# Softmax sums of wide attention moved from two engines to VectorE, two heads per add, with two buffers

## What was changed

All adds go to VectorE. One instruction now adds two heads (128 x 1024 elements), so there are two a step: one after each maximum. `sums` gets two buffers by unit, so a unit's first add waits for the sum matmul of the unit before the last. The matmul of the sums, the inversion, the scaling and the output matmul come two steps later.

```diff
--- before.py
+++ after.py
@@ -850,7 +850,7 @@
     SLOTS = 3
     S_BANK, S_BANKS = 2, 4
     O_BANK = 6
-    SUM_STEP, INVERT_STEP, SCALE_STEP, Y_STEP = 2, 5, 7, 9
+    SUM_STEP, INVERT_STEP, SCALE_STEP, Y_STEP = 4, 7, 9, 11
     with ExitStack() as ctx:
         def sb(n, shape, dt=F32):
             return ctx.enter_context(nc.sbuf_tensor(f"{name}_{n}", shape, dt))
@@ -868,7 +868,7 @@
         max_parts = sb("max_parts", [P, 32], F16)
         max_rows = sb("max_rows", [32, 2, P], F16)
         m_rows = sb("m_rows", [P, 2, 2, CW], F16)
-        sums = sb("sums", [P, 4, CW])
+        sums = sb("sums", [P, 2, 4, CW])
         sum_sb = sb("sum_sb", [P, CW])
         sums_t = sb("sums_t", [P, 16])
         inverse = sb("inverse", [P, 16])
@@ -887,7 +887,6 @@
         rows_in = sem("rows_in")
         pv_done = sem("pv_done")
         dve_added = sem("dve_added")
-        pool_added = sem("pool_added")
         o_copied = sem("o_copied")
         sums_in = sem("sums_in")
         inverse_ready = sem("inverse_ready")
@@ -1014,10 +1013,9 @@
 
             def sum_up(u):
                 pe.wait_ge(dve_added, adds_through(u * TT + TT - 1))
-                pe.wait_ge(pool_added, adds_through(u * TT + TT - 1))
                 claim(("sum", u, 0))
                 for j in range(4):
-                    mm = nc.tensor.matmul(psum[32 * j:32 * j + 32, bank(("sum", u, 0)), :], ones[:, :], sums[:, j, :],
+                    mm = nc.tensor.matmul(psum[32 * j:32 * j + 32, bank(("sum", u, 0)), :], ones[:, :], sums[:, u % 2, j, :],
                                           start=True, stop=True)
                 mm.then_inc(ring_ready, 1)
 
@@ -1095,7 +1093,6 @@
                             act.wait_ge(pv_done, old + 1)
                             last = old + 1 if old % TT == 0 else old
                             act.wait_ge(dve_added, adds_through(last))
-                            act.wait_ge(pool_added, adds_through(last))
                         nc.scalar.activation(probs[:, 4 * (s % SLOTS) + j, :], psum[:, bank(("score", s, j)), :],
                                              ACT.Exp, scale=exp_scale).then_inc(ring_taken, 1)
                 p = s + OFF
@@ -1110,19 +1107,6 @@
             copy_sums(UNITS - 1)
             copy_y(UNITS - 1)
 
-        def add_up(eng, engine, s, j, added):
-
-            u, kt = s // TT, s % TT
-            if kt == 0:
-                return
-            if kt == 1 and u:
-                eng.wait_ge(ring_ready, entry["sum", u - 1, 0] + 1)
-            eng.wait_ge(ring_taken, entry["score", s, j] + 1)
-            if kt > 1:
-                eng.wait_ge(added, adds_through(s - 1) - 1 + j % 2)
-            before = probs[:, 4 * ((s - 1) % SLOTS) + j, :] if kt == 1 else sums[:, j, :]
-            engine.tensor_tensor(sums[:, j, :], before, probs[:, 4 * (s % SLOTS) + j, :], ALU.add).then_inc(added, 1)
-
         @block.vector
         def _(dve):
             def take_max(p, j0):
@@ -1144,6 +1128,22 @@
                 nc.vector.scalar_tensor_tensor(max_parts[:, 16:32], neg_max[:, :], 1.0 / MAX_UNIT,
                                                max_parts[:, 0:16], ALU.mult, ALU.subtract).then_inc(parts_ready, 1)
 
+            def add_up(s, j):
+
+                u, kt = s // TT, s % TT
+                if kt == 0:
+                    return
+                if kt == 1 and u > 1:
+                    dve.wait_ge(ring_ready, entry["sum", u - 2, 0] + 1)
+                dve.wait_ge(ring_taken, entry["score", s, j + 1] + 1)
+                if kt > 1:
+                    dve.wait_ge(dve_added, adds_through(s - 1) - 1 + j // 2)
+                at = 4 * ((s - 1) % SLOTS) + j
+                before = probs[:, at:at + 2, :] if kt == 1 else sums[:, u % 2, j:j + 2, :]
+                at = 4 * (s % SLOTS) + j
+                nc.vector.tensor_tensor(sums[:, u % 2, j:j + 2, :], before, probs[:, at:at + 2, :],
+                                        ALU.add).then_inc(dve_added, 1)
+
             def invert(u):
                 dve.wait_ge(sums_in, 16 * (u + 1))
                 after(dve, inverse_out, 16 * u)
@@ -1153,12 +1153,14 @@
                 s = p - OFF
                 if p < STEPS:
                     take_max(p, 0)
+                if 1 <= s <= STEPS:
+                    add_up(s - 1, 0)
+                if p < STEPS:
                     take_max(p, 2)
                     if p % TT == TT - 1:
                         split_max(p // TT)
                 if 1 <= s <= STEPS:
-                    for j in (0, 1):
-                        add_up(dve, nc.vector, s - 1, j, dve_added)
+                    add_up(s - 1, 2)
                 if TT < s < STEPS and s % TT == INVERT_STEP:
                     invert(s // TT - 1)
             invert(UNITS - 1)
@@ -1182,8 +1184,6 @@
             nc.gpsimd.memset(ones[:, :], 1.0).then_inc(consts_set, 1)
             nc.gpsimd.memset(m_rows[:, :, :, :], 0.0).then_inc(consts_set, 1)
             for s in range(STEPS):
-                for j in (2, 3):
-                    add_up(pool, nc.gpsimd, s, j, pool_added)
                 if s > TT and s % TT == SCALE_STEP:
                     scale_out(s // TT - 1)
                 if s > TT and s % TT == Y_STEP + 1:
```

## What the kernel has to compute

```python
# layer 2 attention, H, KV, DH = 16, 4, 64, x already normalised
q = rope(x @ Wq)            # 16 heads of 64
k = rope(x @ Wk); v = x @ Wv # 4 heads of 64, each used by 4 query heads
attn = softmax(q @ k.T / sqrt(64))   # 2048 x 2048 for each of 16 heads
y = concat(attn @ v) @ Wo
```

## Where the time went without the edit

| | before |
|---|---|
| time, median of 3 runs | 4624.51 us (4617.83 to 4628.22) |
| the profiled execution: its time, its span | 4616.47 us, 4614.7 us |
| busy over the span: PE, DVE, ACT, POOL | 84%, 75%, 59%, 24% |
| first and last start of a wide maximum | 1771.1 us, 3215.8 us |
| 2400 to 2600 us: PE, DVE, ACT, POOL busy | 186.54, 156.65, 89.52, 98.32 us |
| the same: granted clock | 1.00 |

### One profiled run, no edit

How to read it: one execution, slowest core, us unless ns; L and a number is a source line. 1 busy time by engine, 2 the same in 40 slices (tenths; PEclk the granted TensorE clock), 3 DMA queues, 4 the chain that set the end, 5 groups by cost and what they waited for, 6 DMA issues and landing times. The chain is left out here.

```text
span 4614.7 us, 76234 instructions
## 1 busy us (share of the span) xinstructions
PE 3865.6 (84%) x30202; PEld 1343.2 (29%) x30202; DVE 3446.1 (75%) x3641; ACT 2700.8 (59%) x4915; POOL 1111.2 (24%) x802
## 2 busy tenths in 40 slices
PE   5888894678888776899999999999789688888687
PEld 2222222222222232233333333333244222222332
DVE  5999974399999346777777777778521399999288
ACT  2999992259999621344444444444433279999455
POOL 1000000100000033345545554555511100000055
PEclk6999997779999987999999999999989789999899
DMA  2000000110000010000000000000020200000030
GB/s 62 2 5 4 2 4 4 50 26 4 2 5 5 8 48 6 1 6 10 6 6 6 10 6 6 7 9 6 10 80 31 45 6 5 4 2 5 4 80 30
DMA packets 54342, 71.31 MB, mean 15 GB/s; under 512 B 20176, under 2 KB 32097, under 8 KB 53345
## 3 DMA queue, kind: packets, MB, share of 16 engines
q1 hardware_dynamic: 54000, 66.58, 5.4%
HBM read 55.41 MB, written 8.00 MB: 14 GB/s over the span
## 5 line engine op out<-in xcount | busy, mean ns | idle before, releaser
L625 DVE TENSOR_REDUCE att_tile_max<-psum 128x2 f32<-128x1024 f32 x1536 | 1745.4, 1212 | 66.3 <-PE psum L487 66.0
L607 ACT ACTIVATE att_probs<-psum 128x512 f32<-128x512 f32 x3072 | 1630.4, 597 | 109.6 <-PE psum L499 73.2
L1099 ACT ACTIVATE att_probs<-psum,exp_scale 128x512 f32<-128x512 f32 x1024 | 619.5, 688 | 679.4 <-PE psum L994 631.0
L518 PE MATMUL psum<-att_probs,v_ext 128*32 128x256 f32 x12288 | 983.0, 392 | 29.2 <-ACT att_o_sb L592 29.2
L1131 DVE TENSOR_REDUCE att_tile_max<-psum 128x2 f32<-128x1024 f32 x512 | 624.2, 1219 | 328.9 <-PE psum L975 328.9
L487 PE MATMUL psum<-k_all,q_all 24*128 24x512 f16 x3072 | 626.8, 405 | 211.1 <-DVE att_tile_max L625 185.5
L1124 POOL TENSOR_TENSOR att_sums<-att_sums,att_probs 128x512 f32<-128x512 f32 x448 | 616.7, 1399 | 445.4 <-ACT att_probs L1099 445.3
L499 PE MATMUL psum<-q_all,k_all 26*128 26x512 f16 x3072 | 675.3, 387 | 3.8
L1124 DVE TENSOR_TENSOR att_sums<-att_sums,att_probs 128x512 f32<-128x512 f32 x448 | 500.2, 1157 | 6.2 <-ACT att_probs L1099 6.2
L1011 PE MATMUL psum<-att_probs,att_v_all 128*64 128x512 f32 x2048 | 495.4, 605 | 0.0
L663 POOL TENSOR_TENSOR att_o_sb<-att_o_sb,att_inverse_all 128x512 f32<-128x512 f32 x48 | 59.5, 1272 | 1574.9 <-DMA att_inverse_all<-inv 1574.9
(11 more groups left out here) (330 smaller groups left out, 3473.4 us busy)
## 6 DMA issues: line engine op xcount, KB each, us to landing
moe_gate<-gates_dram SPq DMA_DIRECT2D x64, 256.0 KB, 3.3
att_inverse_all<-inv SPq DMA_DIRECT2D x64, 128.0 KB, 2.9
moe_w<-in_l_w SPq DMA_DIRECT2D x24, 256.0 KB, 6.0
k_all<-k SPq DMA_DIRECT2D x36, 96.0 KB
q_all<-q SPq DMA_DIRECT2D x36, 96.0 KB
k<-proj_parts SPq DMA_DIRECT2D x12, 256.0 KB
q<-proj_parts SPq DMA_DIRECT2D x12, 256.0 KB
att_inverse_all<-inv SPq DMA_DIRECT2D x48, 64.0 KB
```

The source lines that it names most:

```text
L518: mm = nc.tensor.matmul(psum[32 * j:32 * j + 32, O_BANK, at], v_ext[:, kt, 4 * g + j, :], probs[:, 4 * (s % SLOTS) + j, at], start=kt == 0 ...
L607: nc.scalar.activation(probs[:, 4 * (s % SLOTS) + j, :], psum[:, bank(("score", s, j)), :], ACT.Exp, scale=float(8 ** -0.5) / HALF_SCALE * ...
L625: nc.vector.tensor_reduce(tile_max[:, (p // TT) % 2, j0:j0 + 2, i // CH, i % CH], psum[:, 2 * (n % 2):2 * (n % 2) + 2, :], AX.X, ALU.max). ...
L1099: nc.scalar.activation(probs[:, 4 * (s % SLOTS) + j, :], psum[:, bank(("score", s, j)), :], ACT.Exp, scale=exp_scale).then_inc(ring_taken, 1)
```

## Forecast, written ahead of the run

The prediction took a closed loop between VectorE and TensorE as the bound. 237 steps going from 5.70 to 5.19 us save 121 us, less a few for imperfect overlap: 114 us less, so 4510 us, range 4488 to 4548.

## Measured

Run time went down by 2.5%.

| | before | after |
|---|---|---|
| time, median | 4621.17 us (4616.5 to 4628.22, 4 runs) | 4505.45 us (4503.4 to 4513.8, 4 runs) |
| span of the profiled execution | 4614.7 us | 4504.5 us |
| steps with both maxima and adds, from the stage's trace | 1866 to 3217 us: 1351 us | 1868 to 3102 us: 1234 us |

The ratio is 0.9752, 95% interval 0.9733 to 0.9771: 116 us less. The two stretches of the last row differ by 117 us, so the whole gain lies in the steps in which wide attention makes maxima and adds side by side. The spans of the two profiled executions differ by 110 us, as their instructions outside that stretch, which the change leaves alone, took some 7 us longer in the second.

What follows compares the result with a forecast made beforehand.

Steps and rivals of the forecast that it cites:

- The bound: In steps with maxima and adds, a closed loop between VectorE and TensorE bounds the kernel, at 5.70 us a step.
- the idle time between the two maxima: VectorE idles about 1.15 us a step between first and second maximum, while the second pair of score matmuls runs.
- The sum: Over 237 steps with both maxima and scores, 5.70 falls to 5.19 us: 121 us, given as 114 us less.
- The new bound: TensorE becomes the bound: 5.00 us a step without adds, 83 us per unit of 16 steps, or 5.19 a step.
- imperfect overlap: A few us of the 121 us saved over the 237 steps are given back, leaving 114 us less.
- the silent GpSimd: Without GpSimd's adds VectorE's adds get faster: two took 2.60 us beside them, 1.28 us with GpSimd idle.
- The second buffer: It removes the wait for the sum matmul at each unit's start, which lies inside the 5.70 us step; no separate size.
- The way to a slower kernel: Wide add near 1.17 us per head, VectorE needs 7.1 us a step, kernel about 4960 us; chance of slower 0.03.

## Review

### Why the prediction was right

**The bound.** The claim was that a closed loop bound the old kernel: VectorE takes the first maximum, idles while TensorE refills the two PSUM banks, takes the second, and only then does two adds that stand ahead of the next maximum. This held. When in the changed kernel VectorE's order alone was put back to maximum, maximum, add, add, the time was 4616.2 us, against 4505.45 us with the change and 4619.61 us for the kernel before in the same set of runs, and VectorE again idled 0.92 us between the maxima in a step of 5.55 us. The order of maxima and adds is the main cause of the 116 us: it alone moves 111. One reading was off without harm: the prediction put the idle time between the two maxima at 1.15 us a step. That is the mean of all idle time ahead of maxima, the turn of a unit included; between the two maxima of a step with adds the kernel before has 0.92 us too (ahead of the maximum at 2643.47 us of its trace). The sum used the length of the step and not this gap.

**The new bound.** The claim was that TensorE would then set a step of 5.0 us, 5.19 with the unit's share of sum and output matmuls. The changed kernel shows steps of 4.99 us, 5.22 in the mean, and TensorE busy for 5.00 us of a stretch of 5.00 and for 1226.92 of all 1234. VectorE had more room than the 4.8 to 5.0 us a step that the prediction gave it, which added up printed durations: in the traces a maximum or an add with nothing to wait for starts 1.14 us after the one before it, which makes some 4.6 us. When two of the four heads' adds went back to GpSimd in the new order, VectorE's adds fell from 376.5 to 271.0 us in 900 us and the mean step stayed at 5.22 us.

**The sum.** The forecast was 237 steps shortened by 0.51 us each, 121 us less, and with a few us for imperfect overlap given back, 114. The stretch with these steps went from 1351 to 1234 us, 117 us less: from 5.70 to 5.21 us a step, where 5.19 was forecast. In it TensorE idled for 7 us. The medians of the kernel differ by 116 us and the two profiled executions by 110, since the rest of the program took some 7 us longer in one than in the other.

**GpSimd.** The prediction listed the silent GpSimd as a second relief for VectorE's adds, without a price of its own. The adds did get cheaper: 1.25 us in the mean for two heads, where one head had taken 1.12 beside GpSimd's. But VectorE now has twice as many heads to add, and with heads 2 and 3 back on GpSimd in the new order the kernel took 4508.78 us against 4505.45, and the two ratios' intervals overlap. So the move between engines is worth about 3 us in the new order, no more than these runs can resolve. In the old order, with two buffers in both, it is worth 12 us: 4616.2 us with all adds on VectorE, 4628.6 us with half of them on GpSimd. Whether two heads in one instruction matter by themselves is not shown.

**The second buffer, a step without a price.** The prediction said that the second buffer takes away the wait for the sum matmul at each unit's start, counted that wait in the 5.70 us of the old step, and did not see that the new order makes it dearer. In the old order VectorE's adds stood behind both maxima, and a late sum matmul delayed only them. In the new order an add stands between two maxima that TensorE waits for. With one buffer and the early sum matmul, the changed kernel took 4553.22 us: 48 us more. Fourteen pauses of TensorE of 2.5 us each, one a unit, make 35 of them, and a lower clock behind seven of the pauses an estimated 11. The same two buffers added to the kernel before, without the new order, cost 9 us (4628.6 us). So they are no gain by themselves, and without them the new order gives 66 us (4553.22 against 4619.61) in place of about 114. The total came out right because the prediction took the changed kernel with its buffers as a whole; its reason for them was not the one that counts.

**The way to a slower kernel.** The prediction's way to a slower kernel was an add of two heads that takes about 1.17 us for each head. It took 1.22 us for both.

### What to carry to other kernels

Where an engine takes two results in turn from the same buffers, and its producer refills them only after each, put independent work between the two instead of behind both: here the order of four instructions moved 111 us, and in the good order sharing the adds between two engines moved 3. Before an instruction goes between two links of such a loop, look at everything it waits for: here the wait for a matmul at the end of the step would have given 48 us of it back, so its operand needs a second buffer and its reader a later place. Once the other engine is busy for the whole step (5.00 of 5.00 us), further relief of the first shows up as its idle time alone.

### What the runs showed of the hardware

A GpSimd add and a VectorE add that both read two tensors in SBUF slow each other. In the order maximum, add, maximum, add with GpSimd's adds present, a VectorE add of 128x512 took 674 to 1783 ns with a median of 684, and a GpSimd add 1258 to 1764 ns:

```profile
L1124 POOL TENSOR_TENSOR att_sums<-att_sums,att_probs x448: 1258/1276/1764, 1887.4 to 3183.4; 128x512 f32<-128x512 f32 x150
L1124 DVE TENSOR_TENSOR att_sums<-att_sums,att_probs x448: 674/684/1783, 1890.8 to 3181.6; 128x512 f32<-128x512 f32 x150
```

The slow ones are those that overlap, as these stretches of VectorE and then of GpSimd show (start us, us; x2 is two adds in a row):

```profile
2551.65 0.68 DVE L1124 TENSOR_TENSOR att_sums<-att_probs 128x512 f32<-128x512 f32 x1
...
2554.02 1.08 DVE L1124 TENSOR_TENSOR att_sums<-att_probs 128x512 f32<-128x512 f32 x1
```

```profile
2548.35 2.50 POOL L1124 TENSOR_TENSOR att_sums<-att_probs 128x512 f32<-128x512 f32 x2 [7.11 <-ACT att_probs L1099]
2553.28 2.95 POOL L1124 TENSOR_TENSOR att_sums<-att_sums,att_probs 128x512 f32<-128x512 f32 x2 [2.43 <-ACT att_probs L1099]
```

At 2551.65 us GpSimd's pair has ended and VectorE's add takes 0.68 us. At 2554.02 us GpSimd is at work: VectorE's add takes 1.08 us, and GpSimd's pair 2.95 us instead of 2.50. Over the whole stage no VectorE add that had no GpSimd instruction beside it took over 0.69 us. In the kernel before the median on VectorE was 934 ns. So the new order by itself let more of VectorE's adds run beside an idle GpSimd, which was not expected. The maxima, which read PSUM, never took over 1.23 us in any of these kernels. The Trainium skill, "SBUF — State Buffer", section "Who interferes with whom", says that a VectorE instruction with two SBUF inputs contends with a GpSimd instruction that reads SBUF, and one with at most one SBUF input outside the 2-port modes does not. The adds agree with the first part (0.68 against 1.08 us) and the maxima with the second (at most 1.23 us).

TensorE's clock also fell behind some pauses at a unit's start of the kernel with one buffer. All fourteen of these pauses last 2.49 us. Behind seven of them, those that end at 1964.8, 2052.7, 2312.7, 2486.2, 2746.3, 2920.3 and 3093.8 us, matmuls of 0.39 us took 0.64 us for about 3 us; behind the other seven they did not. One pause of each kind, first the 6 us and then the whole unit behind it (columns: the stretch, its length, busy us of PE, its weight loads, DVE, ACT and POOL, the granted clock):

```profile
2140.50:2146.50 6.00, 6.00 (x46) 2.24 (x48) 5.74 (x6) 2.42 (x4) 0.00 (x0) 1.00 0.01 3
2312.70:2318.70 6.00, 5.99 (x34) 2.19 (x36) 4.41 (x4) 2.53 (x4) 0.00 (x0) 0.72 0.01 3
```

```profile
2140.50:2226.60 86.10, 83.31 (x589) 29.00 (x589) 74.39 (x67) 41.08 (x69) 4.70 (x3) 1.00 0.02 7
2312.70:2400.00 87.30, 84.85 (x589) 29.53 (x589) 73.63 (x67) 41.18 (x69) 4.75 (x3) 0.98 0.03 7
```

The same 589 matmuls keep TensorE busy for 1.5 us longer in the second unit. So a pause that costs 2.5 us by itself cost about 4 in seven of fourteen cases here. What sets the two kinds of pause apart is not shown by any run.
